# One pipeline for the late weight turns, the last self-attention tile and the first head scores; clears and loads on other engines

### Which function is being tuned?

```python
# x, ctx: (32, 64, 256) float32; D = 256
x = layernorm(x + self_attention(x, Wq, Wk, Wv, Wo))      # attention over the 256 features of a sequence
x = layernorm(x + gamma * cross_attention(x, ctx, ctx))   # 8 heads of 8 rows each
x = layernorm(x + ffn(x))

def ffn(x):      # 16 experts, the best 6 of a token, I = 176, and one shared expert
    scores = softmax(x @ gate_w.T); topk_w, topk_ids = top_k(scores, 6); topk_w /= topk_w.sum(-1)
    out = sum over experts e of combine[:, e] * (silu(g) * u) @ w2[e].T,   g, u = split(x @ w13[e].T)
    return out + (silu(sg) * su) @ sw2.T,                                  sg, su = split(x @ sw13.T)
```

### What was edited?

SyncE, not ScalarE, issues the loads of gate_w and w2, ahead of its loop. GpSimd, not VectorE, writes the nine clears of ks, vs and qs, behind its own constants. `load2` of tiles 0, 1 and 2 is spread among the last two steps of the first stage. The last tile's step is taken apart on TensorE, ScalarE and VectorE, and its pieces stand between the late turns (`TURNED` gives their order; the shared expert's w13 now goes through the halves of `b34` too, with the last tile's own w13) and the head scores. Its output projection goes to `b56`. `final_scale(TS)` moves from the dense experts to the tail.

```diff
--- before.py
+++ after.py
@@ -376,7 +376,6 @@
                 for p in range(2):
                     step(2 * i + p, p, True, i)
             step(T - 2, 0, True, T // 2 - 1)
-            step(T - 1, 1, False, T // 2 - 1)

         def tiles3(eng, step):

@@ -413,6 +412,9 @@


         LOAD, STORE, STACK = 16 * NB, 16 * NB * 2, 16 * 2
+        TURNED = ((T - 1, 0), (T - 1, 1), 6, 7, 8, 9, 10, 11, (E, 0), (E, 1), 5, 0, 2, EA, 1, 3, (E + 1, 0), (E + 1, 1),
+                  4, 12, 13, 14, 15, 16, 17)
+        INSIDE = 6

         def w13_part(e, c):
             return w13T[:, e, c, :] if isinstance(e, int) else w13T[:, bass.ds(e, 1), c, :].rearrange("p o g -> p (o g)")
@@ -474,8 +476,14 @@
                 sp.wait_ge(s_xsp, 6 * t + 6)
                 store_parts(sp, x_parts, xpt, t, s_xd)

-            tiles2(sp, step)
-
+            sp.dma_start(gw_in[:, :], gate_w).then_inc(s_gw, 16)
+            for c in range(DC):
+                pairs = w2_in[:, c, :].rearrange("p (m i) -> p m i", m=MS)
+                w2_c = w2.rearrange("(m k) (c p) i -> c k p m i", k=2, p=P)[c]
+                sw2_c = sw2.rearrange("(c p) (k i) -> c k p i", p=P, k=2)[c]
+                for k, at, i, j in ((0, 0, 0, I), (1, M1, 0, P), (1, R1, P, I)):
+                    sp.dma_start(pairs[:, 0:MS - 1, at:at + j - i], w2_c[k][:, :, i:j]).then_inc(s_w2, 16)
+                    sp.dma_start(pairs[:, MS - 1, at:at + j - i], sw2_c[k][:, i:j]).then_inc(s_w2, 16)

             def load2(t, p):
                 if not isinstance(t, int) or t >= 3:
@@ -487,9 +495,15 @@
                 nat = c_nat[t] if isinstance(t, int) else c_nat[bass.ds(t, 1)].rearrange("o p q -> (o p) q")
                 sp.dma_start(c_in2[p][:, :], nat).then_inc(s_c2[p], 16)

+            with sp.Fori(0, T // 2 - 1) as i:
+                for p in range(2):
+                    step(2 * i + p, p, True, i)
             sp.wait_ge(s_zero, 9)
-            for t in range(3):
-                load2(t, t)
+            load2(0, 0)
+            step(T - 2, 0, True, T // 2 - 1)
+            load2(1, 1)
+            step(T - 1, 1, False, T // 2 - 1)
+            load2(2, 2)

             def place_rows(u, b, p):
                 sp.wait_ge(s_n2T, u + 1)
@@ -576,6 +590,11 @@
                 pool.sem_inc(s, n)
             pool.sem_inc(s_const, 1)

+            for p in range(3):
+                pool.memset(ks[p][:, :, :], 1.0).then_inc(s_zero, 1)
+                pool.memset(vs[p][:, :, :, HD:VW], 1.0).then_inc(s_zero, 1)
+                pool.memset(qs[p][:, :, :, :], 0.0).then_inc(s_zero, 1)
+
...
@@ -742,10 +762,10 @@
                                            v_aug[p][:, f, b, :], start=(f == 0), stop=(f == DC - 1))
                 mm.then_inc(s_pv, 1)

-            def project_out(t):
+            def project_out(t, to):
                 pe.wait_ge(s_at, 2 * t + 2)
                 for c in range(DC):
-                    mm = pe.matmul(b2[:, D:2 * D], attnT[:, c, :, :].rearrange("p b s -> p (b s)"), w_o[:, c, :],
+                    mm = pe.matmul(to, attnT[:, c, :, :].rearrange("p b s -> p (b s)"), w_o[:, c, :],
                                    start=(c == 0), stop=(c == DC - 1))
                 mm.then_inc(s_op, 1)
@@ -758,20 +778,41 @@
                     mm = pe.transpose(b1[:, k * RB:(k + 1) * RB], wblk[p][:, k, c * P:(c + 1) * P], ident[0:RB, 0:RB])
                 mm.then_inc(s_wTp, 1)

+            def turn_late(n):
+                item = TURNED[n]
+                o = (b34[:, 0:512], b34[:, 512:1024])[n % 2]
+                if n >= 2:
+                    pe.wait_ge(s_w2a, n - 1)
+                if isinstance(item, tuple):
+                    e, c = item
+                    if c == 0:
+                        pe.wait_ge(s_wb[e % 2], 16 * (e // 2 + 1 + (e >= E)))
+                    for k in range(4):
+                        mm = pe.transpose(o[:, k * RB:(k + 1) * RB], wblk[e % 2][:, k, c * P:(c + 1) * P], ident[0:RB, 0:RB])
+                elif item == EA:
+                    pe.wait_ge(s_gw, 16)
+                    for c in range(DC):
+                        mm = pe.transpose(o[:, c * E:(c + 1) * E], gw_in[:, c * P:(c + 1) * P], ident[0:E, 0:E])
+                else:
+                    at = item // 2 * W2P
+                    own, rest = at + item % 2 * M1, at + (R0, R1)[item % 2]
+                    for c in range(DC):
+                        mm = pe.transpose(o[:, c * P:(c + 1) * P], w2_in[:, c, own:own + P], ident[:, :])
+                        mm = pe.transpose(o[:, D + c * P:D + (c + 1) * P], w2_in[:, c, rest:rest + P], ident[:, :])
+                mm.then_inc(s_w2p, 1)
+
             def step(t, p, more, i):

                 turn_max(t)
-                if more:
-                    project(t + 1, 1 - p)
+                project(t + 1, 1 - p)
                 scores_T(t, p)
-                if more:
-                    scores(t + 1, 1 - p)
+                scores(t + 1, 1 - p)
                 turn_w13(t, p, 0, i + 1)
                 weigh(t, p)
                 if not isinstance(t, int):
                     front(t + 2, p, i + 1)
                 turn_w13(t, p, 1, i + 1)
-                project_out(t)
+                project_out(t, b2[:, D:2 * D])

             front(0, 0, 0)
             pe.wait_ge(s_w, 48)
@@ -796,36 +837,6 @@
                 pe.wait_ge(s_ks[p], STACK * (i + 1))


-            for e in range(E, EA):
-                for c in range(DC):
-                    turn_w13(e, e % 2, c, E // 2 + 2)
-            pe.wait_ge(s_ln, 3 * T + 1)
-
...
-                    pe.wait_ge(s_w2a, j - 1)
-                if j == EA:
-                    for c in range(DC):
-                        mm = pe.transpose(o[:, c * E:(c + 1) * E], gw_in[:, c * P:(c + 1) * P], ident[0:E, 0:E])
-                else:
-                    for c in range(DC):
-                        at = j // 2 * W2P
-                        mm = pe.transpose(o[:, c * P:(c + 1) * P], w2_in[:, c, at + j % 2 * M1:at + j % 2 * M1 + P], ident[:, :])
-                        mm = pe.transpose(o[:, D + c * P:D + (c + 1) * P],
-                                          w2_in[:, c, at + (R0, R1)[j % 2]:at + (R0, R1)[j % 2] + P], ident[:, :])
-                mm.then_inc(s_w2p, 1)
-                if j == 9:
-                    loaded2(0, 0)
-                if 9 <= j < 9 + H:
-                    for n in range(2 * (j - 9), 2 * (j - 8)):
-                        head_scores(n // H, 0, n // H, n % H, 0)
...
-            pe.wait_ge(s_w2a, EA + 1)
             sT = (b34, b56)
@@ -947,13 +958,43 @@
                             head_scores(u + 3, t + 1 + b, 1 - b, h, p2 if b else p1)
                     turn_sums(u, b)

-            turn_max2(0)
-            pe.wait_ge(s_n2T, 1)
-            turn_values(0, 0, 0)
+            def first_scores(n):
+                head_scores(n // H, 0, n // H, n % H, 0)
+
+            turn_max(T - 1)
+            turn_late(0)
+            turn_late(1)
+            scores_T(T - 1, 1)
+            pe.wait_ge(s_wT, DC * (T - 1) + 1)
+            pe.wait_ge(s_ln, 3 * (T - 1) + 1)
+            loaded2(0, 0)
+            first_scores(0)
+            first_scores(1)
+            pe.wait_ge(s_w2, 16 * 6 * DC)
+            turn_late(2)
+            turn_late(3)
+            weigh(T - 1, 1)
+            first_scores(2)
+            first_scores(3)
+            turn_late(4)
+            turn_late(5)
+            project_out(T - 1, b56[:, D:2 * D])
+            for n in range(INSIDE, len(TURNED)):
+                turn_late(n)
+                if 10 <= n < 22:
+                    first_scores(n - 6)
+                if n == 17:
+                    turn_max2(0)
+                if n == 19:
+                    pe.wait_ge(s_n2T, 1)
+                    turn_values(0, 0, 0)
+                if n == 22:
+                    loaded2(1, 0)
+                if 22 <= n < 24:
+                    head_scores(2, 1, 0, n - 22, 1)
+            pe.wait_ge(s_w2a, len(TURNED))
             pair_scores_T(0, 0, 0, 0)
-            loaded2(1, 0)
-            for h in range(2):
-                head_scores(2, 1, 0, h, 1)
+            pe.wait_ge(s_ln, 3 * T + 1)
             tiles3(pe, step2)


@@ -1167,17 +1208,42 @@
...
+            def copy_rows(t):
+                act.wait_ge(s_nTp, t + 1)
+                act.copy(nrow[:, :], b7b[0:NPART, 0:NB * D]).then_inc(s_nT, 1)
+
+            def exps1(t):
+                act.wait_ge(s_st, t + 1)
+                act.activation(prob1[:, :, :, :].rearrange("p b c n -> p (b c n)"), b56[:, :], ACT.Exp,
+                               scale=SCALE).then_inc(s_p1, 1)
+
+            def copy_late(n):
+                item = TURNED[n]
+                src = (b34[:, 0:512], b34[:, 512:1024])[n % 2]
+                act.wait_ge(s_w2p, n + 1)
+                if item == 5:
+                    act.wait_ge(s_xc, T)
+                if item == 12:
+                    act.wait_ge(s_csp, 6 * T)
+                    act.wait_ge(s_xsp, 6 * T)
```

(91 more changed lines are left out.)

### What did one profiled run look like?

The page is one execution under the profiler, slowest core; times in us unless marked ns, Lnnn a source line. Parts: engine busy times, 40 slices in busy tenths (PEclk is TensorE's granted clock), DMA queues, the critical chain, the costliest instruction groups (busy, mean ns, idle before and its releaser), DMA issues.

```text
span 937.2 us, 18444 instructions
## 1 busy us (share of the span) xinstructions
PE 865.8 (92%) x5206; PEld 566.8 (60%) x5207; DVE 501.8 (54%) x1271; ACT 378.9 (40%) x761; POOL 251.7 (27%) x482
## 2 busy tenths in 40 slices
PE   4599999988999999999899997999999999999986
PEld 2367677664444444444677774767677676777764
DVE  6166666646888888886675232322222222247573
ACT  1133333345666677666223232233333333322221
POOL 3034334311111111111227774000000000077772
PEclk8699999979999999999799998999999999999999
DMA  4666667671432432420002222133333333233331
GB/s 113 154 152 147 163 151 160 153 177 37 93 86 52 91 84 54 92 48 3 1 7 102 96 101 84 46 102 93 99 99 95 95 101 90 78 105 96 108 107 40
DMA packets 94483, 88.01 MB, mean 94 GB/s; under 512 B 12700, under 2 KB 83052, under 8 KB 94444
## 3 DMA queue, kind: packets, MB, share of 16 engines
q1 hardware_dynamic: 60512, 48.00, 21.1%
q10 hardware_dynamic: 27596, 22.21, 8.4%
q0 software_dynamic: 6336, 17.31, 5.9%
HBM read 51.04 MB, written 36.04 MB: 93 GB/s over the span
## 4 chain that ended last, share of the span: by engine, by line
PE 71%; POOL 11%; issue 6%; DVE 6%; ACT 2%; ACTq 2%; DMA 1%; SPq 0%; POOLq 0%; DVEq 0%
PE bank L1073 10%; PE bank L1088 7%; PE bank L863 7%; POOL spare L635 6%; PE bank L851 6%; PE bank L790 6%; PE bank L996 6%; POOL back L646 4%; PE bank L741 3%; PE bank L694 3%; PE bank L1067 3%; PE bank L1013 2%; PE bank L730 2%; PE bank L748 2%; PE bank L1080 2%
## 5 line engine op out<-in xcount | busy, mean ns | idle before, releaser
L1419 DVE TENSOR_REDUCE nmax<-bank 128x2 f32<-128x512 f32 x256 | 164.0, 685 | 49.7 <-PE bank L790 47.7
L996 PE MATMUL bank<-w13T,aT_all 128*128 128x352 f32 x448 | 155.7, 471 | 0.0
L1231 ACT ACTIVATE arena<-bank 128x1024 f32<-128x1024 f32 x128 | 126.8, 1015 | 12.9 <-PE bank L851 12.8
L646 POOL DMA_INDIRECT back<-y_rows,slot_i x66 | 67.2, 1018 | 237.8 <-DMA y_rows<-yg 219.0
L1073 PE MATMUL bank<-w13T,xgT 128*128 x324 | 111.1, 465 | 0.1
L996 PEld LDWEIGHTS bank<-w13T,aT_all 128*128 128x128 f32 x448 | 81.2, 194 | 27.4 <-issue 1.9
L1265 ACT ACTIVATE dsilu<-bank 128x176 f32<-128x176 f32 x112 | 35.6, 318 | 151.3 <-PE bank L996 151.3
L1088 PE MATMUL bank<-w2T,hidT 128*128 x324 | 83.2, 379 | 0.6 <-ACT hidT L1304 0.6
L790 PE MATMUL bank<-ks,qs 128*128 128x256 bf16 x512 | 79.6, 276 | 1.5 <-DVE nmax L1419 0.8
L863 PE MATMUL bank<-arena,vs 128*32 128x256 f32 x1024 | 77.9, 389 | 0.1
L851 PE MATMUL bank<-qs,ks 128*128 128x512 bf16 x256 | 74.2, 388 | 4.2 <-DMA qs<-nrow 2.5
(11 more groups left out here) (179 smaller groups left out, 1275.3 us busy)
## 6 DMA issues: line engine op xcount, KB each, us to landing
xg<-spare SPq DMA_DIRECT2D x81, 128.0 KB, 2.2
y_rows<-yg ACTq DMA_DIRECT2D x81, 128.0 KB, 1.8
spare<-w2T SPq DMA_DIRECT2D x64, 128.0 KB, 2.3
qs<-spare SPq DMA_DIRECT2D x32, 256.0 KB, 4.3
spare<-w2T SPq DMA_DIRECT2D x64, 96.0 KB, 3.7
ks<-spare SPq DMA_DIRECT2D x32, 192.0 KB, 3.4
aT_all<-in_L_ffn_w ACTq DMA_DIRECT2D x16, 352.0 KB
w2T<-in_ctx SPq DMA_DIRECT2D x32, 64.0 KB, 3.2
```

Of the source, the lines that this page charges most:

```text
L646: pool.indirect_dma_start(out=back[t % 3][:, k, :], out_offset=None, in_=y_rows[:, :], in_offset=bass.IndirectOffsetOnAxis(ap=slot_i[:, n: ...
L996: mm = pe.matmul(bUp[n % 3], aT_all[:, t, c, :], w13T[:, 2 * m + h, c, :], start=(c == 0), stop=(c == DC - 1))
L1231: act.activation(prob2[:, k, :, :, :].rearrange("p c h q -> p (c h q)"), sT[k % 2][:, :], ACT.Exp, scale=SCALE).then_inc(s_ex, 1)
L1419: dve.tensor_reduce(nmax2[b][:, :, h % 2, h // 2], sS[h % 2][:, :].rearrange("p (c f) -> p c f", c=DC), AX.X, ALU.max, negate=True).then_i ...
```

### What were the times without the change?

| what | value |
|---|---|
| median of 3 executions | 942.61 us (938.65 to 945.18) |
| profiled execution, its own time / its span | 938.93 us / 937.2 us |
| TensorE busy | 865.8 us (92%) |
| VectorE busy | 501.8 us (54%) |
| ScalarE busy | 378.9 us (40%) |
| GpSimd busy | 251.7 us (27%) |
| mean granted TensorE clock | 0.967 |

### Did it help?

Change in run time: -3.5%.

The changed kernel takes 907.93 us (median of 4, 907.73 to 908.90) against 942.75 us for the kernel before (median of 4, 938.65 to 945.18). The ratio is 0.9654, 95% interval 0.9627 to 0.9681: 3.5% faster. The profiled execution took 908.9 us, its span is 906.8 us, 30.4 us under the span of before; the mean clock is 0.984 where it was 0.967.

The account below looks back on a forecast made before the run. The prediction took GpSimd, with its clears, as the start's new limit and the turn, copy, turn round trip as what stays at the seam. Sum: 942.6 - 13 - 8 = 921.6; predicted 922 us, range 910 to 935.

Parts of the forecast that it names:

- The direction: Whole kernel: chance 0.85 of faster by over 1%, 0.12 of within 1%, 0.03 of slower.
- the start: To about 50 us: clears and w2 loads leave the chain of waits, tile 0's norm ends earlier; 13 us gained.
- the seam: Self-attention to cross-attention, 187 to 221 us: earlier loads let scores and maxima run beside turns and last tile; 8 us.
- the moved scaling: One final scaling, moved from the dense experts to the tail; taken to be worth nothing.
- The limit named: In the start: GpSimd, free at about 10 us, then an estimated 19 us of clears before tile 0's norm parts.
- the low clock: At the seam, 190 to 200 us: clock 0.50, where 7.69 us busy would be about 3.9 at full clock.
- The round trip through the two half banks: At the seam: turn, copy, turn stays, so 8 us are counted of about 10 that could go.
- everything behind the seam to shift whole: From the routing on: a chain that should shift whole, with no gain of its own in the sum.

Follow-up runs that it names:

- The seam alone: The changed kernel with its start (clears, gate_w and w2 loads) and its final scaling put back as before; 931.82 us, ratio 0.9920 to the kernel before.

### Why the prediction fell short, and where it was right

Forecast were 922 us with a range of 910 to 935; measured were 907.93 us, 2 us below the range. The direction held. Of the three terms, the start (forecast 13 us, measured 15.0) and the seam (8 and 6.7) held in size but not in what limits them, and the moved scaling, taken to be worth nothing, gave 8.1 us. That last term is the step that failed: with it right, the sum would have been about 914 us.

The main cause of the gain. It is the start: with clears and w2 loads moved alone the kernel took 923.03 us, 15.0 us under the 938.07 us of the kernel before, 1.6 of the 3.5% of the whole. Nearly all of it is ScalarE's time: before, its queue issued the w2 loads from 20.35 to 34.04 us and tile 0's row copy stood behind them until 36.28 us, while TensorE waited 10.7 us for it; with the loads alone moved to SyncE the time was 926.17 us and the first attention product came at 28.3 instead of 42.2 us. The loads themselves took about as long (medians of 5.0 to 6.7 us from issue to landing before, 4.9 to 6.8 with them moved); they only stopped holding a computing engine. The Trainium skill, "DMA: Bandwidth & Descriptors", "Issuing engines are not separate DMA queues", says that issuing from several engines only saves the time that the issuing sequencer takes, usually little beside the transfer. The trace agrees on what is saved, but here it was not little: 13.7 us of the chain for twelve loads.

The start as predicted. The prediction expected GpSimd to be free at 10 us, its clears to take 19 us, and tile 0's norm to wait for them until about 34 us instead of 47, for a gain of 13 us. The clears took 3.51, 1.81 and 0.74 us each, three times each, 18.2 us in all, so that the size, estimated from GpSimd's copies, was right, and so was the gain (14.1 us at the first attention product). The limit named was not. The clears ran from 5.9 to 23.7 us and GpSimd's copies of tile 0 to 27.2 us; then GpSimd stood idle for 6.4 us, until VectorE had the means and variances of tile 0 ready; its rstd started at 34.0 us (48.3 before). So the 34 us came true by luck, by TensorE's own work for tile 0 and not by GpSimd, and no wait of TensorE of 5 to 35 us names GpSimd's norm work. The two waits of 5 us or more there were 5.9 us for GpSimd's constants, and 5.5 us for VectorE's casts, two of which stood still for 2.6 and 1.5 us until a clear beside them ended. So the clears cost their time through VectorE. In the trace it mattered little where the clears stand: with the loads moved already, moving the clears as well gained 4 us at the first scores (12.8 against 16.6 us) and lost most of it again at the casts. The two kernels' medians differ by 3.1 us, which is not explained.

The seam as predicted. The prediction counted 8 us of some 10 us in which TensorE was idle or had a low clock. The seam alone gave 6.7 us (931.82 against 938.53 us). What it had wrong is that loads issued earlier let scores and maxima run beside the turns without waiting: the first load of the second stage's layout still stood behind the stores of tile 13 in SyncE's order and took 7.7 us, and TensorE, which now wants it inside the last tile's step and no longer behind it, stood 6.4 us. Its clock was then low as well, 0.74 in 170 to 180 us, so that the low clock which the prediction counted among the savings had moved and not gone. With that load put one step ahead the kernel took 901.90 us, 5 to 6 us less. The round trip through the two half banks, which the prediction named as what would remain, was not the limit: TensorE waited less than 1 us in all for ScalarE's copies of turned weights.

The term that was missed. The prediction took the moved final scaling to be worth nothing and everything behind the seam to shift whole. It was worth 8.1 us alone (929.97 against 938.07 us) and 8.5 us when put back (916.39 against 907.93 us), and in every trace the stretch from the first scatter to the sparse experts is 106.8 to 107.4 us with the scaling at its old place and 98.3 to 98.5 us with it moved. VectorE works in program order; the scaling of tile 11 stood among the dense experts and waited 11.1 us for a GpSimd rstd that is queued behind all 66 scatters (the last of them started at 574.8 us, the rstd at 576.2), and behind it the gated values of the dense experts (dhid), which VectorE computes and TensorE needs, stood too: TensorE was busy for 3.66 us of 570 to 580. The page of the kernel before had this to be read: 6% of the chain of waits was GpSimd's scatter, and from 500 to 612 us it was half. The prediction took all from the routing on as one chain that shifts whole, without asking which instruction released TensorE at its end.

What is left. 13 + 8 + 8 would have come to 29 us; the three parts measured alone come to 3.31% or 31 us of 938, the comparison of the change has 34.8 us. The kernel before varied from 934 to 945 us over its executions, the changed one by 1.2 us, and the median of the kernel before was 4.2 to 4.7 us higher beside the changed kernel than beside the kernels that hold only a part of the change. What makes it vary was not tried.

### What carries over to other kernels?

An engine that computes should not issue a train of loads that are slow to issue (here up to 3.51 us each) ahead of its first work: read the chain of waits for the q entries of that engine and move them to a queue that has nothing due. A single instruction in an in-order engine that waits for the tail of another engine's long queue (here 66 scatters) stops everything behind it; look in the list of waits for one with count 1 and a length of many microseconds, and place it behind its producer's likely end. When a pipeline is tightened, the next limit can be a transfer still issued at its old place: find it in the waits and move its issue, too. And a stretch between two marks that holds the wait in question, compared over all kernels, separates a small effect better than whole times do.

### What did the runs show of the hardware?

A VectorE cast of four elements a partition, 0.18 us with nothing of GpSimd's beside it, took 2.59 and 1.54 us beside GpSimd clears of 3.51 and 1.83 us, each ending within 0.03 us of the clear's end, while a subtraction of the same size with both inputs from SBUF took 0.16 us inside a clear. The Trainium skill, "SBUF — State Buffer", "Who interferes with whom", describes this as an exclusive hold of a shared port pair, and the trace agrees.

The clear of qs, 4096 bfloat16 elements of zero a partition, took 1.76 us on VectorE, as 2048 uint32, and 3.51 us on GpSimd, as 4096 bfloat16; that of ks, 2048 bfloat16 ones, took about 1.8 us on either (1.76 and 1.81). The Trainium skill, "VectorE: DVE Perf Modes", "Zero memsets can be issued as uint32 (trn2)", says that a zero clear on VectorE can be issued in words of four bytes at half the elements; the trace agrees. The row forms of the clears, first on VectorE (with the loads alone moved), then on GpSimd (changed kernel):

```profile
L1356 DVE MEMSET qs<- 128x2048 uint32 x3 | 5.3, 1765 | 1.1 <-issue 1.1
L1354 DVE MEMSET ks<- 128x2048 bf16 x2 | 3.5, 1765 | 0.8 <-issue 0.8
```

```profile
L596 POOL MEMSET qs<- 128x4096 bf16 x3 | 10.5, 3507 | 0.0
...
L594 POOL MEMSET ks<- 128x2048 bf16 x3 | 5.4, 1811 | 0.9 <-POOL steps L585 0.9
```

The granted clock at one and the same place of the code can differ between kernels that do not differ there: after cross-attention, at 430 to 435 us, it was 0.57 in the changed kernel and 1.00 with the final scaling put back (1.00 there in every stretch from 420 to 455 us), and the way from the first transpose for the routing to the first scatter took 46.4 us (421.1 to 467.5) and 41.7 us (424.9 to 466.6). It was 46.4 to 46.6 us in six of the eight kernels traced, 44.6 us with the first load of the second stage put one step ahead, and 41.7 us with the scaling put back. Marks behind that place can therefore move by 4 to 5 us for no reason that lies in the change; what decides whether the clock stays up there was not tried.

```profile
430.00:435.00 5.00, 5.00 (x14) 2.94 (x13) 1.67 (x5) 0.53 (x2) 0.21 (x1) 0.57 0.00 0
```

```profile
430.00:435.00 5.00, 4.75 (x30) 3.81 (x31) 2.02 (x7) 2.19 (x3) 1.26 (x7) 1.00 0.00 0
```
